# An attention and mixture-of-experts layer: shared-expert products in three rounded passes, the router in four strips, and a reordered front

## What was changed

Four things are changed together.

- Gate and up weights and `x_t` are each split into a head in a rounded fp32 type (F32R) and a low part, the rest. Each fp32 product becomes three F32R matmuls: head by head, head by low, low by head. ScalarE rounds the gate weights, GpSimd the up weights and both low parts; VectorE splits `x_t` in four pieces (`split_x`).
- The router's four products become eight fp32 matmuls of 32 output rows each, of the head and the low part of `x_t`, placed on four groups of columns of TensorE. The sum over the two k-slices is taken in the following turning matmul against `both_k`.
- The first orders of the front change: the weights `sgu` are loaded earlier and the value weights later and on another queue; ScalarE copies more of the turned `x_t`; the first half's latents and up products come ahead of the second half's.
- The one-hot step on VectorE and the ranking matmuls on TensorE stand later among the score pairs. The zeros that fill the sorted tokens come from a part of `hid`.

```diff
+            sp.dma_start(sgu, sgu_w.rearrange("(p k) n -> p k n", k=KH)).then_inc(sgu_in, 16)
             sp.dma_start(up_wt, up_w).then_inc(upw_in, 16)
             sp.dma_start(up_bias[:, :], up_b).then_inc(upw_in, 16)
-            sp.dma_start(sgu, sgu_w.rearrange("(p k) n -> p k n", k=KH)).then_inc(sgu_in, 16)
...
+            turned_x(0, 0)
+            turned_x(1, 0)
+            act.wait_ge(sgu_in, 16)
+            act.wait_ge(xn_ready, NT)
+            nc.scalar.copy(gate_head[:, :, :], sgu[:, :, 0:F]).then_inc(gate_head_ready, 1)
+            act.wait_ge(latw_in, 32)
+            turned_x(0, 1)
+            latents(0)
+            act.wait_ge(upw_in, 32)
+            up_copy(0)
+            up_copy(1)
+            latents(1)
+            up_copy(2)
+            up_copy(3)
...
+            def split_x(c, k):
+                tt = slice(c * HALF, (c + 1) * HALF)
+                nc.vector.tensor_copy(x_head[c][:, k, :], x_t[:, k, tt]).then_inc(x_head_ready, 1)
+                dve.wait_ge(x_head_ready, 2 * c + k + 1)
+                nc.vector.tensor_tensor(x_low[:, k, tt], x_t[:, k, tt], x_head[c][:, k, :].bitcast(F32), ALU.subtract).then_inc(x_low_ready, 1)
+
+            dve.wait_ge(lat_psum, 1)
+            dve.wait_ge(xt_ready_a, 2)
+            split_x(0, 0)
+            split_x(0, 1)
...
+            split_x(1, 0)
+            split_x(1, 1)
...
-            route(nc.vector.tensor_tensor(onehot, pick2, pickmax.unsqueeze(2).to_broadcast([P, NT, E]), ALU.is_equal))
-            nc.vector.tensor_copy(onehot_bf, onehot.rearrange("p t e -> p (t e)")).then_inc(onehot_ready, 1)
             for n in range(16, 18):
                 row_max(n, 1, n % 16)
             v_out(6)
             v_out(7)
             for n in range(18, 20):
                 row_max(n, 1, n % 16)
+            route(nc.vector.tensor_tensor(onehot, pick2, pickmax.unsqueeze(2).to_broadcast([P, NT, E]), ALU.is_equal))
+            nc.vector.tensor_copy(onehot_bf, onehot.rearrange("p t e -> p (t e)")).then_inc(onehot_ready, 1)
+            for n in range(20, 22):
+                row_max(n, 1, n % 16)
             dve.wait_ge(rank_psum, 1)
             nc.vector.tensor_copy(ranks.rearrange("p a t e -> p (a t e)"), ps[:, 7, 0:2 * NT * E]).then_inc(ranks_ready, 1)
-            for n in range(20, AHEAD):
+            for n in range(22, AHEAD):
                 row_max(n, 1, n % 16)
...
+            pool.wait_ge(sgu_in, 16)
+            pool.wait_ge(gate_head_ready, 1)
+            nc.gpsimd.tensor_tensor(sgu_low[:, :, 0:F], sgu[:, :, 0:F], gate_head[:, :, :].bitcast(F32), ALU.subtract).then_inc(gate_low_ready, 1)
+            nc.gpsimd.tensor_copy(up_head[:, :, :], sgu[:, :, F:GU]).then_inc(up_head_ready, 1)
+            pool.wait_ge(up_head_ready, 1)
+            nc.gpsimd.tensor_tensor(sgu_low[:, :, F:GU], sgu[:, :, F:GU], up_head[:, :, :].bitcast(F32), ALU.subtract).then_inc(up_low_ready, 1)
...
-                last = pe.matmul(ps[:, SHARED_BANKS[n], :], sgu[:, k, w * F + fc:(w + 1) * F:KF], x_t[:, k, c * HALF:(c + 1) * HALF],
-                                 start=(k == 0), stop=(k == KH - 1))
+                bank, head = ps[:, SHARED_BANKS[n], :], sgu_head[w][:, k, fc:F:KF]
+                pe.matmul(bank, head, x_head[c][:, k, :], start=(k == 0), stop=False)
+                pe.matmul(bank, head, x_low[:, k, c * HALF:(c + 1) * HALF], start=False, stop=False)
+                last = pe.matmul(bank, sgu_low[:, k, w * F + fc:(w + 1) * F:KF], x_head[c][:, k, :], start=False, stop=(k == KH - 1))
...
+            turn_x(0)
+            pe.wait_ge(latw_in, 32)
+            latents(0)
+            turn_x(1)
+            pe.wait_ge(upw_in, 32)
             up_product(0)
             up_product(1)
+            latents(1)
             up_product(2)
             up_product(3)
...
-            def router_product(c):
-                pe.wait_ge(turned_ready, 3 + c)
-                for k in range(KH):
-                    last = pe.matmul(ps[0:E, 6 + c, :], router_t[:, k, :], x_t[:, k, c * HALF:(c + 1) * HALF],
-                                     start=(k == 0), stop=(k == KH - 1))
+            def router_products():
+
+                pe.wait_ge(turned_ready, 3)
+                pe.wait_ge(router_ready, 1)
+                pe.wait_ge(x_low_ready, 4)
+                for low in range(2):
+                    for c in range(2):
+                        for k in range(KH):
+                            row = STRIP * (2 * c + k)
+                            part = x_low[:, k, c * HALF:(c + 1) * HALF] if low else x_head[c][:, k, :]
+                            last = pe.matmul(ps[row:row + STRIP, 6, :], router_strips[:, k, :], part.bitcast(F32), start=(low == 0), stop=(low == 1))
                 last.then_inc(lgt_psum, 1)
...
-            pe.wait_ge(lgt_ready, 2)
+            pe.wait_ge(lgt_ready, 1)
+            pe.wait_ge(both_k_ready, 1)
             for t in range(NT):
-                pe.transpose(ps[:, 6, t * E:(t + 1) * E], logit_t[0:E, t * P:(t + 1) * P], ident[0:E, 0:E]).then_inc(lg_psum, 1)
+                pe.matmul(ps[:, 6, t * E:(t + 1) * E], logit_t[:, t % 4 * P:(t % 4 + 1) * P], both_k[:, t // 4, :],
+                          start=True, stop=True).then_inc(lg_psum, 1)
...
+            max_pair(20)
+            sgu_product(24)
+            sgu_product(25)
             pe.wait_ge(onehot_ready, 1)
...
             pe.matmul(ps[:, 7, NT * E:2 * NT * E], ones_bf[:, :], onehot_bf, start=True, stop=True).then_inc(rank_psum, 1)
-            max_pair(20)
-            sgu_product(24)
-            sgu_product(25)
             max_pair(22)
```

More of the change, by code:

```diff
@@ L118, in build_kernel @@
         stacks = nc.alloc_sbuf_tensor_at("stacks", [P, NG, STACK], F32R, offset=arena_at + 4 * STACKS_AT)
+        resid_at = (nc.sbuf_base + 31) // 32 * 32
         resid = sb("resid", [P, NT, H])
@@ L123, in build_kernel @@
         probs = sb("probs", [P, 2, GH, HALF])
+        work_at = (nc.sbuf_base + 31) // 32 * 32
         work = sb("work", [P, 6 * T])
         hid = sb("hid", [P, KF, T])
+        den_at = (nc.sbuf_base + 31) // 32 * 32
         den = sb("den", [P, 4, HALF])
@@ L176, in build_kernel @@
         lat = temp(T)
-        logit_t = words(STACKS_AT + (NG - 1) * STACK, T)
+        logit_t = words(STACKS_AT + (NG - 1) * STACK, HALF)
         lat_wt = temp(KH * P).rearrange("p (k n) -> p k n", k=KH)
@@ L183, in build_kernel @@
         router_t = temp(KH * E).rearrange("p (k e) -> p k e", k=KH)
+        router_strips = temp(KH * STRIP).rearrange("p (k e) -> p k e", k=KH)
+        both_k = temp(2 * E).rearrange("p (c e) -> p c e", c=2)
         te = "p (t e) -> p t e"
@@ L206, in build_kernel @@
         sgu = work[:, 2 * T:4 * T].rearrange("p (k n) -> p k n", k=KH)
+        gate_head = nc.alloc_sbuf_tensor_at("gate_head", [P, KH, F], F32R, offset=resid_at)
+        up_head = nc.alloc_sbuf_tensor_at("up_head", [P, KH, F], F32R, offset=den_at)
+        sgu_head = [gate_head, up_head]
+        sgu_low = nc.alloc_sbuf_tensor_at("sgu_low", [P, KH, GU], F32R, offset=work_at + 4 * 2 * T)
+        x_head = [nc.alloc_sbuf_tensor_at(f"x_head{c}", [P, KH, HALF], F32R, offset=(resid_at, den_at)[c] + 4 * T) for c in range(2)]
+        x_low = nc.alloc_sbuf_tensor_at("x_low", [P, KH, T], F32R, offset=work_at + 4 * 4 * T)
         xn = work[:, 0:2 * T].rearrange("p (t d) -> p t d", t=NT)
@@ L215, in build_kernel @@
         gathered = xn
+        zeros = hid[:, 3, HALF:HALF + H]
         probs_w = probs[:, :, :, :].rearrange("p a j t -> p (a j t)")
@@ L257, in build_kernel @@
         v_psum, v_ready = sem("v_psum"), sem("v_ready")
+        gate_head_ready, up_head_ready, gate_low_ready, up_low_ready = sem("gate_head_ready"), sem("up_head_ready"), sem("gate_low_ready"), sem("up_low_ready")
+        x_head_ready, x_low_ready = sem("x_head_ready"), sem("x_low_ready")
+        router_set, router_ready, both_k_ready = sem("router_set"), sem("router_ready"), sem("both_k_ready")
         lgt_psum, lgt_ready, lg_psum, lg_ready = sem("lgt_psum"), sem("lgt_ready"), sem("lg_psum"), sem("lg_ready")
@@ L324, in _ @@
                 sp.dma_start(sin_t[lo:lo + SIDE, :], rope_s[SIDE - lo:P - lo, :]).then_inc(rope_in, 16)
+            sp.dma_start(v_wt, v_w).then_inc(vw_in, 16)
+            sp.dma_start(v_bias, v_b.partition_broadcast(P)).then_inc(vw_in, 16)
             sp.wait_ge(ones_ready, 2)
@@ L436, in _, with turned_x, latents @@
             act.dma_start(resid[:, 6:8, :], x_dram[:, 6:8, :]).then_inc(x_in[3], 16)
-            act.dma_start(v_wt, v_w).then_inc(vw_in, 16)
-            act.dma_start(v_bias, v_b.partition_broadcast(P)).then_inc(vw_in, 16)
             act.wait_ge(half_set, 1)
             nc.scalar.activation(esc[:, :], minus_half[:, :], ACT.Silu).then_inc(tables_in, 1)
[L443 to L447, removed]
+            def turned_x(k, hf):
+                act.wait_ge(xt_psum, 2 * hf + k + 1)
```

(60 more changed lines are left out.)

## What the kernel has to compute

```python
x = L0_attn_hidden_states                        # 1 x 1024 x 256, fp32
xn = layernorm(x)
out = x + attention(xn) + moe(xn)

# attention: 16 heads of width 16, latents of 64
q_half = (xn @ Wq_down.T + bq_down) @ Wq_up.T + bq_up
k_half = (xn @ Wkv_down.T + bkv_down) @ Wk_up.T + bk_up
q, k = concat(q_half, rotary(q_half)), concat(k_half, rotary(k_half))
attn = softmax(q k^T / 4) v;   attention = attn @ Wo.T + bo

# moe: 8 experts, the best one for each token, and a shared expert of width 512
logits = xn @ router_w.T
score = sigmoid(best logit) for the best expert, 0 for the others
routed = sum_e (up_e * silu(gate_e)) @ down_proj[e]       # of score * xn
shared = (silu(xn @ shared_gate_w) * (xn @ shared_up_w)) @ shared_down_w
```

## The kernel as it stood

| | before |
|---|---|
| median of 3 runs | 344.94 us (344.06 to 345.05) |
| profiled execution, its own time | 344.85 us |
| span of the profiled execution | 343.1 us, 6129 instructions |
| TensorE matmul busy | 327.9 us (96%), 2016 instructions |
| TensorE weight load busy | 179.1 us (52%), 2017 instructions |
| VectorE busy | 253.6 us (74%), 311 instructions |
| ScalarE busy | 219.0 us (64%), 385 instructions |
| GpSimd busy | 147.9 us (43%), 144 instructions |
| mean granted clock of TensorE | 0.99 |

### Profiler output for the unedited kernel

One profiled execution on the slowest core, in us unless ns is written; L12 is line 12 of the kernel. 1 busy time (PEld: TensorE's weight loads), 2 busy tenths in 40 slices (PEclk: granted clock), 3 DMA queues, 4 the chain that ended last, 5 costly groups with the idle time before them and its releaser, 6 DMA issues.

```text
span 343.1 us, 6129 instructions
## 1 busy us (share of the span) xinstructions
PE 327.9 (96%) x2016; PEld 179.1 (52%) x2017; DVE 253.6 (74%) x311; ACT 219.0 (64%) x385; POOL 147.9 (43%) x144
## 2 busy tenths in 40 slices
PE   6899997998999999999999999999989999999994
PEld 2464564443333333433333333334878888888883
DVE  6457489688899999999999997193785756657123
ACT  1384213145888888888888889996665675666200
POOL 6208974143976030060603004143788844534062
PEclk9999999699999999999999999999999999999999
DMA  7843908349082196400013000744111111111044
GB/s 215 272 129 120 183 1 262 91 126 184 3 231 79 45 418 276 188 2 2 2 34 153 3 1 3 304 173 127 41 46 48 46 46 61 46 46 47 15 111 150
DMA packets 19590, 37.14 MB, mean 108 GB/s; under 512 B 4420, under 2 KB 11972, under 8 KB 18404
## 3 DMA queue, kind: packets, MB, share of 16 engines
q1 hardware_dynamic: 15312, 30.03, 27.6%
q0 software_dynamic: 1264, 4.06, 3.9%
q10 hardware_dynamic: 2992, 2.75, 2.6%
HBM read 26.39 MB, written 10.22 MB: 107 GB/s over the span
## 4 chain that ended last, share of the span: by engine, by line
PE 77%; DVE 9%; issue 6%; POOL 3%; DMA 2%; ACT 1%; POOLq 0%; ACTq 0%; DVEq 0%
PE ps L1214 21%; PE ps L1222 20%; PE ps L1058 7%; PE ps L1121 5%; PE ps L1324 5%; DVE negmax L646 4%; PE ps L1309 3%; PE ps L1306 3%; PE ps L1311 3%; POOL work L1020 2%; PE ps L1318 2%; DMA work<-sorted_y,dest_i 1%; PE ps L1100 1%; PE ps L1276 1%; PE ps L1045 1%
## 5 line engine op out<-in xcount | busy, mean ns | idle before, releaser
L646 DVE TENSOR_REDUCE negmax<-ps 128x1 f32<-128x1024 f32 x128 | 152.9, 1220 | 20.7 <-PE ps L1121 20.2
L522 ACT ACTIVATE probs<-ps 128x512 f32<-128x512 f32 x172 | 92.0, 601 | 13.6 <-PE ps L1214 10.1
L1121 PE MATMUL ps<-stacks 48*128 48x512 f32 x256 | 86.5, 452 | 4.1 <-DVE negmax L646 4.1
L1214 PE MATMUL ps<-stacks 50*128 50x512 f32 x256 | 88.7, 448 | 0.1
L1214 PEld LDWEIGHTS ps<-stacks 50*128 50x128 f32 x256 | 38.1, 184 | 58.9 <-ACT probs L522 35.2
L1222 PE MATMUL ps<-probs,v_ones 128*32 128x256 f32 (+1 forms) x568 | 51.8, 436 | 0.0
L522 ACT ACTIVATE resid<-ps 128x512 f32<-128x512 f32 x84 | 45.6, 603 | 7.7 <-PE ps L1214 6.6
L995 POOL TENSOR_TENSOR staged<-arena,staged 128x1024 fp32r<-128x1024 f32 x15 | 35.6, 2373 | 31.2 <-ACT staged L550 31.2
L1121 PEld LDWEIGHTS ps<-stacks 48*128 48x128 f32 x256 | 35.6, 188 | 16.4 <-DVE negmax L646 12.9
L550 ACT CAST staged<-arena 128x1024 fp32r x30 | 31.2, 1044 | 12.5 <-PE ps L1311 12.4
L1058 PE MATMUL ps<-work 128*128 128x512 f32 x64 | 35.1, 668 | 0.9 <-ACT probs L511 0.9
(11 more groups left out here) (146 smaller groups left out, 399.8 us busy)
## 6 DMA issues: line engine op xcount, KB each, us to landing
arena<-gate_up SPq DMA_DIRECT2D x8, 1024.0 KB, 6.7
arena<-down SPq DMA_DIRECT2D x8, 512.0 KB, 7.9
parts_k<-parts SPq DMA_DIRECT2D x8, 256.0 KB
parts_q<-parts SPq DMA_DIRECT2D x8, 256.0 KB
sorted_x<-den POOLq DMA_DIRECT2D x1, 1920.0 KB, 8.4
tile_x<-sorted_x SPq DMA_DIRECT2D x15, 128.0 KB, 2.0
sorted_y<-probs ACTq DMA_DIRECT2D x15, 128.0 KB, 1.7
stacks<-parts_k SPq DMA_DIRECT2D x6, 256.0 KB, 4.3
```

The costliest lines, as they stand in the source:

```text
L522: nc.scalar.activation(probs_of[step % 3][:, j, :], ps[:, ring_bank(e), :], ACT.Exp, scale=HD ** -0.5).then_inc(ring_read, 1)
L646: nc.vector.tensor_reduce(negmax[:, c, side, 4 * jj + qt:4 * jj + qt + 1], ps[:, 2 + 2 * (i % 2):4 + 2 * (i % 2), :], AX.XY, ALU.max, nega ...
L1121: last = pe.matmul(ps[:, 2 + 2 * (n % 2) + kh, :], q_stack[rows, g, c, jj, qt * P:(qt + 1) * P], k_stack[rows, g, jj, kh * HALF:(kh + 1) * ...
L1214: pe.matmul(ps[:, ring_bank(e), :], k_stack[rows, g, j % SLOTS, kt * P:(kt + 1) * P], q_stack[rows, g, c, j % SLOTS, :], start=True, stop= ...
```

## On the chip

New time over old: 1.0096, so slower.

| | before | changed |
|---|---|---|
| median, timed side by side | 344.5 us (343.87 to 345.05) | 348.17 us (345.71 to 350.21) |
| ratio, with 95% interval | | 1.0096 [1.0052, 1.0139] |
| span of the profiled execution | 343.1 us | 346.0 us |
| mean granted clock | 0.990 | 0.976 |
| first and last row maximum start | 25.6 and 208.0 us | 28.7 and 209.7 us |

What follows compares the result with a forecast made beforehand. TensorE was taken to bound the kernel from about 25 to 46 us and after 61 us, VectorE between. Savings 2.4 + 2.0 + 1.7 + 1.7 - 1.5 = 6.3 us, cut to 5.8 for new waits, gave 339.1 us, range 334.0 to 344.4.

Steps and rivals of the forecast that it cites:

- Twelve products on the chain before 46 us and ten after 61 us: Shared-expert products that TensorE's chain waits for: shorter ones save 2.4 us before 46 us and 2.0 us after 61 us.
- all later steps move earlier with it: Everything behind the front gains the summed 6.3 us, less half a microsecond left for new waits: 5.8 us.
- the forecast 0.2 us: Saving per shared-expert product on TensorE: three rounded passes taken at 0.8 us replace one product of 1.02 us.
- VectorE's idle time behind TensorE's scores: In the first 92 us VectorE sits idle 15.4 us, nearly all behind TensorE's scores; cited as sign that TensorE sets the pace.
- The later one-hot step keeps TensorE fed and recovers 1.7 us of slow clock: After 61 us, at a granted clock of 0.66: the one-hot step behind later maxima recovers about 1.7 us.
- The first maximum starts 1.5 us later: In the front: VectorE's four added splits and ScalarE's wait for the weights delay the first row maximum about 1.5 us.
- The router saves 1.7 us: In the front on TensorE: the router's two blocks of 1.81 us run as concurrent strips, 1.7 us saved.
- A strided weight load of 0.315 us may set a pass at 0.32 us: In TensorE's three passes: weights read at a stride of four could make a product 0.95 us instead of 0.66 us.
- The strongest way to slower: Weight splitting holds the first score pair back 4 us, strided loads eat the gain, low clock lasts longer: 347 us; slower 0.10.

## Review

### Why the prediction was wrong

The main cause: the time that the change took from TensorE did not reach the end. By the 25th of the 128 row maxima, at 73 us, the changed kernel had made up its late start of 3.1 us and was 0.2 us ahead. Then TensorE's granted clock fell once more to the lower of its two levels (1.2 of 2.4 GHz), from about 77 to 87 us, where it had been 1.00 before the change, and at the 33rd maximum the kernel was 1.8 us behind. The rest of the 2.9 us between the two profiled spans, 1.2 us, is a longer gap in the tail, whose cause is open. Over 60 to 90 us the clock cost TensorE 6.8 us of full-speed time, 3.4 us before.

Two runs show that less work on TensorE brings the low clock. In the kernel before, with 11 us of its products left out and nothing else touched, the clock lost 8.5 us of full-speed time: that run led by 2.3 us at the 25th maximum, was 0.8 us behind at the 33rd, and took 345.2 and 345.4 us for 344.8 us. And with about 4.5 us of passes repeated on TensorE the changed kernel's clock was 1.00 from 40 to 100 us in the profiled execution, and the median was 345.76 us, where the changed kernel measured 348.17 and 348.48 us; the ratios to before are 1.0041 [1.0012, 1.0070] against 1.0096 [1.0052, 1.0139] and 1.0092 [1.0051, 1.0133], so the intervals just overlap. Of the 4.0 us between the profiled spans of these two, 2.5 us lie in the row maxima, 0.3 us in the start and 1.2 us in the gap of the tail. The Trainium skill, "TensorE: Matmul & The Clock Gate", section "What's actually happening", says that TensorE's default is the throttled state and that activity releases it; the two runs agree, with three low stretches of 0.83, 0.72 and 0.60 where work was left out and none where it was repeated. Which of the waits makes the clock fall is not shown: without GpSimd's operations on the weights TensorE had the same two waits for row maxima as ahead of the changed kernel's first fall, 1.1 and 0.6 us, and the clock stayed at 1.00 there.

Point by point:

- Twelve products on the chain before 46 us and ten after 61 us give 4.4 us, and all later steps move earlier with it: this step failed most. The size was near: two products take 0.31 us less, 0.16 us each for the forecast 0.2 us. That the end would follow was wrong. From the first maximum to the eleventh the change gained 1.3 us (18.1 for 19.4 us), where the twelve products and the router had been put at 4.1 us; at 35 us two row maxima, 2.35 us, had taken over the chain. VectorE's idle time behind TensorE's scores, 15 us, was read as time that faster products win back. Ahead of 60 us that held in part: it fell from 11.5 to 7.6 us. From 60 to 92 us it rose from 3.8 to 6.1 us, since the low clock came back for longer. With the 11 us left out it moved the same way, to 9.1 us and to 6.7 us.
- The later one-hot step keeps TensorE fed and recovers 1.7 us of slow clock: it did where it was looked for. In 60 to 70 us the clock is 0.83 for 0.66, 1.7 us of full-speed time, and TensorE waits 1.11 and 0.64 us there for 2.21 and 0.34 us. But the second low stretch, from about 77 to 87 us, costs 5.1 us of full-speed time in 70 to 90 us. The forecast had no term for it.
- The first maximum starts 1.5 us later: it was 3.1 us (28.7 for 25.6 us). VectorE's splits run beside GpSimd's three operations on the weights, and a subtraction of 0.69 us took 2.72 us, a cast of 0.42 us took 1.19 us. With GpSimd's operations left out all four subtractions took 0.69 us again, and the median was 346.38 us. The holding is not the whole delay: in a second profiled execution of the changed kernel the chain went through no split, but through the new order of latents on TensorE, of which the first took 3.64 us at the low clock for 1.95 us at full clock, and the first maximum stood at 29.1 us. By estimate that path alone gives 29.1 - 1.7 = 27.4 us at full clock, 1.8 us late, and the held splits add 1.3 us. No run at full clock confirms it: with either taken back the first maximum still stood at 30.2 and 28.9 us, in executions whose clock was also low at 12 to 16 us.
- The router saves 1.7 us: its product does (1.85 us for 3.62 us), but the eight turning matmuls behind it, now of 128 rows by 128, take 1.9 us for 0.6 us, so about half a microsecond is left.
- A strided weight load of 0.315 us may set a pass at 0.32 us: it does not. At full clock the passes start 0.23 to 0.24 us apart, and the loads overlap.
- The strongest way to slower had named weights split so late that the first score pair comes 4 us later, strided loads that eat the gain, and more time at the low clock, at 347 us and with a chance of 0.10. The late start and the clock came, the strided loads did not matter.

Whether the change would win anything at full clock is not shown. With the repeats the stretch from first to last row maximum is 178.5 us for 182.4 us before, 3.9 us shorter, and the late start takes 2.8 us of it (28.4 for 25.6 us). That execution, the one with the highest clock of its run (0.997), took 343.8 us, level with the kernel before in its executions at 0.995 (343.7 to 344.1 us); but by estimate the repeats hold its chain for 1.4 us, and the median is still 0.4% above before.

Open is also why the gather in the tail waited 3.1 us after the last store for 2.0 us before. In the three profiled executions of the changed kernel and its variants without repeats this gap is 3.1 to 3.9 us, in the three with repeats it is 2.0 to 2.1 us, and with the work left out of the kernel before it is 2.0 us too. So part of what the repeats gained lies there, at a granted clock of 1.00, and is not explained. The router and the moved loads were not run alone.

### What to carry to other kernels

Where two engines wait for each other in turn, making one faster turns its work into waiting, and on TensorE waiting can cost twice, since the granted clock falls: read the clock stretch by stretch before counting saved matmul time as gain. A cheap probe is to leave out or repeat some of the work with nothing else changed: if the time does not move when work is left out, or improves when it is repeated, the work does not set the end. Then compare the start of the same operation in both traces, the first, the 25th, the 33rd, to see where a lead is won and where it is lost. Splits that feed a faster matmul are better placed where VectorE and GpSimd don't work on the same memory at once; no run here tried such a place.

### What the runs showed of the hardware

- VectorE's operations on SBUF take longer while GpSimd works there: a subtraction 2.72 for 0.69 us and a cast 1.19 for 0.42 us. Row maxima, which read PSUM, stay at 1.17 to 1.23 us. The Trainium skill, "GPSIMD Engine Reference", section "8. Key points", says that the two share SBUF interfaces and that VectorE's two-port modes and operations with two SBUF inputs are the ones in contention; the subtraction has two SBUF inputs, and the trace agrees with 2.72 us for 0.69 us.
- A weight load at a stride of four lasts 0.31 us for 0.19 us without the stride, yet passes of 512 columns with such loads start 0.235 us apart at full clock, against 0.23 us with unstrided ones.
- The low clock also showed in the first stretches of some executions: the first latents took 3.75 us at 0.50 and 1.95 us at 1.00.
